# Centring the weights once instead of the tokens in every layer norm

### What does this kernel compute?

```python
def _layernorm(x, axis=-1, eps=1e-05):
    m = jnp.mean(x, axis=axis, keepdims=True)
    v = jnp.var(x, axis=axis, keepdims=True)
    return (x - m) / jnp.sqrt(v + eps)
...
idx = jnp.clip(x[..., None] + offsets, 0, INP_SIZE - 1)     # offsets -4 to 4
h = jnp.einsum('btkh,ohk->bto', emb[idx], W) + b
...
# attention, on y = _layernorm(h)
phase = tanh(tanh(y @ w1.T + b1) @ w2.T + b2) * PI           # for keys and for queries
value = y @ vw.T + vb
mem_real, mem_imag = cumsum(cos(phase_k) * value), cumsum(sin(phase_k) * value)
h = h + sum_k(mem_real * cos(phase_q) + mem_imag * sin(phase_q)) / norm
...
# experts, on y = _layernorm(h)
H = gelu(y @ W1 + b1)
probs = softmax(H @ Wg + bg); e = argmax(probs)
h = h + probs[e] * (H @ Wd[e] + bd[e])
```

### What does the change do?

The rows of the encoder weights (key and query), of the value weights and of the up weights are centred once, by a TensorE product with a matrix `centre` (identity minus 1/64 in each of two diagonal blocks), in round 1. The layer norm then scales the uncentred rows: the mean is not subtracted from the tokens, and the variance is the mean of squares minus the square of the mean, not below zero. ScalarE squares the uncentred rows. The loads of the up weights move from the second set of loads to the first.

```diff
@@ -159,10 +160,10 @@
         window_t = sb("window_t", [P, BLOCKS, GT * P])
         conv_ch = sb("conv_ch", [P, HALF])
         sums = {s: sb(f"sums{s}", [P, GT]) for s in (1, 2)}
-        neg_mean = {s: sb(f"neg_mean{s}", [P, GT]) for s in (1, 2)}
+        mean_square = {s: sb(f"mean_square{s}", [P, GT]) for s in (1, 2)}
+        square_sums = {s: sb(f"square_sums{s}", [P, GT]) for s in (1, 2)}
         variance = {s: sb(f"variance{s}", [P, GT]) for s in (1, 2)}
         rstd = {s: sb(f"rstd{s}", [P, GT]) for s in (1, 2)}
-        centred = {s: sb(f"centred{s}", [P, GT, D]) for s in (1, 2)}
         scaled = sb("scaled", [P, GT, D])
         normed = {s: sb(f"normed{s}", [P, GT, 2, D]) for s in (1, 2)}
         squares = {s: normed[s][:, :, 0, :] for s in (1, 2)}
...
             feature_loads = []
             for r in (0, D):
                 feature_loads += [(kq_raw[r:r + D, 0:D], kw1), (kq_raw[r:r + D, D:P], qw1), (v_raw[r:r + D, 0:D], vw)]
+            feature_loads += [(up_raw[0:D, :], w1), (up_raw[D:P, :], w1)]
...
             def inverse_root(eng, s, g):
-                eng.wait_ge(chain_ln[s], g * LN_STEPS + 6)
+                eng.wait_ge(chain_ln[s], g * LN_STEPS + 5)
                 G.tensor_tensor(rstd[s][:, :], variance[s][:, :], minus_half[:, :], ALU.pow)\
...
-                def square(s, g):
-
-                    eng.wait_ge(chain_ln[s], g * LN_STEPS + 3)
-                    S.activation(squares[s], centred[s][:, :, :], ACT.Square).then_inc(chain_ln[s], 1)
+                def square(s, group, job, j):
+
+                    wait_taken(eng, job, j)
+                    eng.sem_inc(square_begun, 1)
+                    S.activation(squares[s], tiles_of(h_all, group), ACT.Square, scale=D ** -0.5)\
+                        .then_inc(squared[s], 1)
...
                     if i == 1:
-                        square(1, 0)
+                        square(1, 0, "conv_tok", 0)
...
                 if attend:
-                    square(2, i - LAG_ATTEND)
+                    square(2, i - LAG_ATTEND, "retrieved_tok", i)
                 if early(i):
-                    square(1, i)
+                    square(1, i, "conv_tok", i)
...
+            V.memset(centre[0:D, D:P], 0.0).then_inc(s_centre, 1)
+            V.memset(centre[D:P, 0:D], 0.0).then_inc(s_centre, 1)
+            dve.wait_ge(s_ident, 2)
+            for rows in (slice(0, D), slice(D, P)):
+                V.tensor_scalar(centre[rows, rows], ident[rows, rows], -1.0 / D, None, ALU.add).then_inc(s_centre, 1)
...
             def split_feature_weights():
 
-                dve.wait_ge(s_feature_loads, 16 * FEATURE_LOADS)
-                link(V.tensor_copy(kq_hi[:, :], kq_raw[:, :]))
-                V.tensor_tensor(kq_lo[:, :], kq_raw[:, :], kq_hi[:, :].bitcast(fp32), ALU.subtract)\
+                dve.wait_ge(s_centred, 1)
+                link(V.tensor_copy(kq_hi[:, :], bank[7][:, 0:P]))
+                V.tensor_tensor(kq_lo[:, :], bank[7][:, 0:P], kq_hi[:, :].bitcast(fp32), ALU.subtract)\
                     .then_inc(s_weights_ready, 1)
-                link(V.tensor_copy(v_parts[:, 0:D], v_raw[:, 0:D]))
+                link(V.tensor_copy(v_parts[:, 0:D], bank[7][:, P:P + D]))
                 V.tensor_copy(v_parts[:, 2 * D:4 * D], v_raw[:, D:3 * D]).then_inc(s_weights_ready, 1)
-                V.tensor_tensor(v_parts[:, D:2 * D], v_raw[:, 0:D], v_parts[:, 0:D].bitcast(fp32), ALU.subtract)\
+                V.tensor_tensor(v_parts[:, D:2 * D], bank[7][:, P:P + D], v_parts[:, 0:D].bitcast(fp32), ALU.subtract)\
                     .then_inc(s_weights_ready, 1)
...
             def split_ffn_weights():
                 dve.wait_ge(s_ffn_loads, 16 * FFN_LOADS)
-                link(V.tensor_copy(up_hi[:, :], up_raw[:, :]))
-                V.tensor_tensor(up_lo[:, :], up_raw[:, :], up_hi[:, :].bitcast(fp32), ALU.subtract)\
+                link(V.tensor_copy(up_hi[:, :], bank[7][:, P + D:P + D + HIDDEN]))
+                V.tensor_tensor(up_lo[:, :], bank[7][:, P + D:P + D + HIDDEN], up_hi[:, :].bitcast(fp32), ALU.subtract)\
...
-            def norm_centre(eng, s, g):
+            def norm_sums(eng, s, g):
 
                 chain = Chain(eng, chain_ln[s], g, LN_STEPS)
                 h = tiles_of(h_all, g)
                 chain(V.tensor_reduce(sums[s][:, :], h, axis=AX, op=ALU.add))
-                chain(V.tensor_scalar(neg_mean[s][:, :], sums[s][:, :], -1.0 / D, None, ALU.mult))
-                chain(V.tensor_tensor(centred[s][:, :, :], h, over_last(neg_mean[s][:, :], D), ALU.add))
+                chain(V.scalar_tensor_tensor(mean_square[s][:, :], sums[s][:, :], 1.0 / (D * D), sums[s][:, :],
+                                             ALU.mult, ALU.mult))
                 return chain
 
-            def norm_variance(s, chain):
-
-                chain.skip()
-                chain(V.tensor_reduce(sums[s][:, :], squares[s], axis=AX, op=ALU.add))
-                chain(V.tensor_scalar(variance[s][:, :], sums[s][:, :], 1.0 / D, EPS, ALU.mult, ALU.add))
+            def norm_variance(eng, s, g, chain):
+
+                eng.wait_ge(squared[s], g + 1)
+                chain(V.tensor_reduce(square_sums[s][:, :], squares[s], axis=AX, op=ALU.add))
+                chain(V.tensor_tensor(variance[s][:, :], square_sums[s][:, :], mean_square[s][:, :], ALU.subtract))
+                chain(V.tensor_scalar(variance[s][:, :], variance[s][:, :], 0.0, EPS, ALU.max, ALU.add))
 
             def norm_apply(eng, s, g):
 
-                chain = Chain(eng, chain_ln[s], g, LN_STEPS, done=6)
+                chain = Chain(eng, chain_ln[s], g, LN_STEPS, done=5)
                 eng.wait_ge(rstd_ready[s], g + 1)
-                chain(V.tensor_tensor(scaled[:, :, :], centred[s][:, :, :], over_last(rstd[s][:, :], D), ALU.mult))
+                chain(V.tensor_tensor(scaled[:, :, :], tiles_of(h_all, g), over_last(rstd[s][:, :], D), ALU.mult))
                 hi, lo = normed[s][:, :, 0, :], normed[s][:, :, 1, :]
                 chain(V.tensor_copy(hi.bitcast(fp32r), scaled[:, :, :]))
                 V.tensor_tensor(lo, scaled[:, :, :], hi, ALU.subtract).then_inc(normed_ready[s], 1)
...
                 if not conv:
                     picks(0)
                 if attend:
-                    ln = norm_centre(eng, 2, i - LAG_ATTEND)
+                    ln = norm_sums(eng, 2, i - LAG_ATTEND)
                 if conv:
                     picks(0)
                 values()
                 if early(i):
-                    norm_variance(1, ln_early)
+                    norm_variance(eng, 1, i, ln_early)
                 picks(1, 2)
                 if attend:
-                    norm_variance(2, ln)
+                    norm_variance(eng, 2, i - LAG_ATTEND, ln)
...
                     if seq == 0:
                         eng.wait_ge(feature_ready, 2 * (i - LAG_ATTEND) + 2)
+                    if isinstance(i, int) and i == LAG_ATTEND:
+                        eng.wait_ge(s_weights_ready, 4)
...
+                if isinstance(i, int) and i == LAG_FEATURES:
+                    eng.wait_ge(s_feature_loads, 16 * FEATURE_LOADS)
+                    eng.wait_ge(s_centre, 4)
+                    eng.wait_ge(s_edge_cols, 2)
+                    T.matmul(bank[7][:, 0:P], centre[:, :], kq_raw, start=True, stop=True)
+                    T.matmul(bank[7][:, P:P + D], centre[:, :], v_raw[:, 0:D], start=True, stop=True)
+                    T.matmul(bank[7][:, P + D:P + D + HIDDEN], centre[:, :], up_raw, start=True, stop=True)\
+                        .then_inc(s_centred, 1)
...
```

More of the change, by code:

```diff
@@ L125, in build @@
         edge_cols = sb("edge_cols", [D, 2 * (EDGE + KSIZE)])
+        centre = sb("centre", [P, P])
         kq_hi = sb("kq_hi", [P, P], fp32r)
@@ L230, in build @@
         s_ident = sem("s_ident")
+        s_centre = sem("s_centre")
+        s_centred = sem("s_centred")
+        square_begun = sem("square_begun")
+        squared = {s: sem(f"squared{s}") for s in (1, 2)}
         s_zero = sem("s_zero")
@@ L265, in build @@
         chain_setup = sem("chain_setup")
-        LN_STEPS, SOFT_STEPS, ADD_STEPS, SETUP_STEPS = 8, 7, 8, 11
-        ZEROED, CONSTS_EARLY, CONSTS, FEATURE_LOADS, FFN_LOADS = 6, 6, 8, 21, 25
+        LN_STEPS, SOFT_STEPS, ADD_STEPS, SETUP_STEPS = 7, 7, 8, 11
+        ZEROED, CONSTS_EARLY, CONSTS, FEATURE_LOADS, FFN_LOADS = 6, 6, 8, 23, 23
         block = ctx.enter_context(nc.Block())
@@ L355, in _ @@
                 sp.dma_start(dst, src).then_inc(s_feature_loads, 16)
-            ffn_loads = [(up_raw[0:D, :], w1), (up_raw[D:P, :], w1),
-                         (gate_w[:, :, 0:EXPERTS], wg.rearrange("(k p) e -> p k e", p=P)),
+            ffn_loads = [(gate_w[:, :, 0:EXPERTS], wg.rearrange("(k p) e -> p k e", p=P)),
                          (gate_b[0:EXPERTS, :], column(bg)), (gate_b[D:D + EXPERTS, :], column(bg)),
@@ L818, in body @@
                     wait_taken(eng, "conv_tok", i)
```

(6 more changed lines are left out.)

### What did one profiled run look like?

How to read it: one execution, slowest core, us unless ns; L and a number is a source line. 1 busy time by engine, 2 the same in 40 slices (tenths; PEclk the granted TensorE clock), 3 DMA queues, 4 the chain that set the end, 5 groups by cost and what they waited for, 6 DMA issues and landing times.

```text
span 644.2 us, 11075 instructions
## 1 busy us (share of the span) xinstructions
PE 565.6 (88%) x3460; PEld 389.0 (60%) x3460; DVE 514.0 (80%) x1030; ACT 356.4 (55%) x595; POOL 426.6 (66%) x436
## 2 busy tenths in 40 slices
PE   3777789999999989899999989899999989887765
PEld 2445366675757666675757666675757666555543
DVE  3066768797989899797979899797979899797872
ACT  1365676564657566564657566564657565544140
POOL 6553526959687686959587686959587671918356
PEclk9797989999999999999999999999999999999898
DMA  5731313132321403132321403132231400000000
GB/s 143 213 109 53 96 53 97 52 91 73 87 76 36 127 16 98 49 90 73 89 74 37 126 16 103 44 90 73 71 92 39 124 18 1 0 17 1 17 16 17
DMA packets 32889, 43.43 MB, mean 67 GB/s; under 512 B 24422, under 2 KB 24678, under 8 KB 32870
## 3 DMA queue, kind: packets, MB, share of 16 engines
q0 software_dynamic: 10240, 37.76, 20.9%
q1 hardware_dynamic: 22630, 5.43, 3.6%
HBM read 38.98 MB, written 4.19 MB: 67 GB/s over the span
## 4 chain that ended last, share of the span: by engine, by line
POOL 28%; PE 22%; issue 21%; DVE 17%; ACT 10%; DMA 1%; POOLq 1%; DVEq 0%; ACTq 0%
POOL window L420 14%; PE bank L992 6%; POOL add L447 4%; DVE scaled L729 4%; PE bank L962 4%; POOL rstd L436 3%; PE bank L972 3%; POOL add L449 3%; ACT normed_t L494 3%; POOL key_lo L462 2%; DVE normed L732 2%; DVE normed L731 2%; ACT L575 2%; PE bank L946 2%; PE bank L979 2%
## 5 line engine op out<-in xcount | busy, mean ns | idle before, releaser
L420 POOL DMA_INDIRECT window<-in_emb,start x128 | 141.4, 1105 | 42.2 <-issue 40.2
L436 POOL TENSOR_TENSOR rstd<-variance,minus_half 128x8 f32<-128x8 f32 x32 | 54.2, 1692 | 91.7 <-DVE variance L723 91.7
L744 DVE TENSOR_TENSOR picked<-bank,weight 128x512 f32<-128x512 f32 x128 | 85.8, 688 | 33.7 <-PE bank L992 29.9
L992 PE MATMUL bank<-down_hi,act_hi 128*128 128x512 f32 x256 | 108.0, 422 | 3.6 <-DVE picked L744 2.2
L502 ACT ACTIVATE window_t<-bank 128x512 f32<-128x512 f32 (+1 forms) x156 | 87.4, 594 | 41.7 <-PE bank L962 41.5
L962 PE MATMUL bank<-ident,window 128*128 128x128 f32 (+1 forms) x640 | 96.6, 286 | 6.5 <-DMA window<-in_emb,start 3.7
L992 PE MATMUL bank<-down_lo,act_hi 128*128 128x512 f32 x256 | 101.7, 397 | 0.0
L992 PE MATMUL bank<-down_hi,act_lo 128*128 128x512 f32 x256 | 101.7, 397 | 0.0
L447 POOL TENSOR_TENSOR add<-picked 128x512 f32<-128x512 f32 x64 | 89.2, 1393 | 7.9 <-DVE picked L744 7.9
L962 PEld LDWEIGHTS bank<-ident,window 128*128 128x128 f32 (+1 forms) x640 | 77.0, 148 | 20.8 <-DMA window<-in_emb,start 4.2
L972 PE MATMUL bank<-window_t,conv_wt 128*64 128x512 f32 (+1 forms) x320 | 73.9, 608 | 1.5 <-ACT window_t L502 1.5
(11 more groups left out here) (146 smaller groups left out, 1097.9 us busy)
## 6 DMA issues: line engine op xcount, KB each, us to landing
out_h<-result SPq DMA_DIRECT2D x16, 256.0 KB, 2.6
window<-in_emb,start POOLq DMA_INDIRECT x128, 3.9
picked<-in_wd SPq DMA_DIRECT2D x2, 256.0 KB
picked<-in_bd SPq DMA_DIRECT2D x16, 2.0 KB
picked<-in_conv_w SPq DMA_DIRECT2D x1, 144.0 KB
conv_wt<-in_conv_w SPq DMA_DIRECT2D x1, 128.0 KB
picked<-in_w SPq DMA_DIRECT2D x2, 64.0 KB
x_rows<-in_x SPq DMA_DIRECT2D x1, 64.0 KB, 1.8
```

Source lines behind the costliest of these rows:

```text
L420: eng.indirect_dma_start(out=window[:, t, 0:WINDOW], out_offset=None, in_=emb, in_offset=bass.IndirectOffsetOnAxis(ap=start8[:, t:t + 1], ...
L436: G.tensor_tensor(rstd[s][:, :], variance[s][:, :], minus_half[:, :], ALU.pow)\
L744: V.tensor_tensor(picked[:, t, :].rearrange("p (e d) -> p e d", e=EXPERTS), bank[BANK_OF[job]][:, :].rearrange("p (e d) -> p e d", e=EXPERTS),
L992: last = T.matmul(bank[b][:, :], a[:, k, cols], w[:, k, :], start=(k == 0 and n == 0), stop=(k == 1 and n == 2))
```

### What were the times without the change?

| | |
|---|---|
| time, median of 3 runs | 645.74 us (645.12 to 647.32) |
| profiled execution | 645.96 us, span 644.2 us |
| mean granted clock of TensorE | 0.98 |
| busy in the span | PE 565.6 us (88%), DVE 514.0 (80%), POOL 426.6 (66%), ACT 356.4 (55%) |
| chain that ended last, by engine | POOL 28%, PE 22%, issue 21%, DVE 17%, ACT 10% |
| root of norm 1 starts in three rounds of the loop | 302.09, 338.28, 374.46 us |
| centring, L716 (VectorE) | 32 times, 22.2 us in all, 693 ns each |
| sum of squares, L722 (VectorE) | 32 times, 21.7 us in all, 678 ns each |
| variance, L723 (VectorE, 128 x 8) | 32 times, 5.5 us in all, 172 ns each |
| root, L436 (POOL) | 32 times, 54.2 us; idle before it 91.7 us, ended by the variance of L723 |
| the four expert sums of L450 (POOL) in one round | 0.99, 0.46, 0.52 and 0.52 us |

### What was expected?

The prediction took a serial ring of VectorE and GpSimd to bound the steady loop, 36.2 us a round. It summed 645.7 - 6.3 - 1 + 3.5 to about 642 and forecast 642.4 us, 639 to 647 in 8 of 10 cases.

### What happened to the run time?

The edit saved 0.99% of the run time.

| | before | after |
|---|---|---|
| time, median of 7 runs | 645.55 us (643.84 to 647.32) | 638.5 us (637.6 to 641.87) |
| ratio, with its 95% interval | | 0.9901 (0.9873 to 0.9929) |
| profiled execution, and its span | 645.96 us, 644.2 us | 637.6 us, 635.9 us |
| root of norm 2 to root of norm 1, loop | 14.70 us | 14.17 us |
| root of norm 1 to the next root of norm 2, loop | 21.49 us | 21.34 us |

The change made the kernel faster by 1.0%. The ratio is that of the means of the seven runs (645.66 and 639.28 us); by the medians it is 0.9891. First GpSimd's timeline in the round of the loop that answers to the earlier trace rows.

The account below looks back on a forecast made before the run.

Parts of the forecast that it names:

- GpSimd's sum: GpSimd's half of the steady loop: its 128x128 sum, 0.99 us beside VectorE's first-norm centring, gets about 0.4 us a round back.
- The centring of norm 2: VectorE's half of the steady loop: 0.69 us goes, some 0.35 arrives, the new subtraction takes 0.2 back: 0.15 us a round.
- The fill: Start of the kernel: weight splitting and first norm wait for the convolution of iteration 1, shifting everything behind: +3.5 us.
- Behind the loop: The drain exposes two norm chains, each shorter by some 0.5 us: -1 us.
- -6.3 in the loop: Steady loop: both engines' halves of the ring together save 0.5 to 0.55 us a round, over some twelve rounds.
- The rival of the prediction: GpSimd's sum stays slow beside another VectorE instruction, TensorE holds the ring, fill costs 4.5 us: about 648 us; slower 0.15.

### Why was the prediction right in its mechanism and too small in its size?

The forecast was 642.4 us (639 to 647) against 645.7. Measured were 638.5 us against 645.55, ratio 0.9901 (0.9873 to 0.9929). The direction was right and each mechanism it named was there. But the gain, 7.05 us by the medians and 6.4 by the means, was about twice the forecast one (3.3 us): the median lies 0.5 us below the range, while the ratio puts the time at 639.3, just inside.

In what follows "norm 1" is the layer norm before the attention and "norm 2" that before the experts; "root" is GpSimd's inverse root of one of them, and a round is one pass of the loop over eight tiles of 128 tokens. A pick is VectorE's product of one tile's expert outputs with the gate weights; pick 7 is the last of a round and frees the PSUM bank into which TensorE writes "scores 0", the next attention scores.

**The main cause: GpSimd's sum is no longer held up by VectorE's centring.** The loop of the kernel before is set by a ring: VectorE works without a gap up to the variance of norm 2, GpSimd then works without a gap (root, gathers, key_lo, two pairs of expert sums) up to the root of norm 1. Among that work is a sum over 128 x 128 which took 0.99 us beside the centring of norm 1, and takes 0.46 us since the centring is gone; the roots moved from 14.70 to 14.17 us apart. With an unread pass of the same 0.69 us and also two SBUF operands put back in its place, the sum took 0.99 us and the roots stood 14.69 us apart; with a pass as long but with one SBUF operand, 0.46 and 14.20. Beside a pick that writes as much but reads one operand from PSUM the sum also took 0.46, so the size of the output is not what counts. Eleven loop rounds at 0.53 us are 5.8 of the 7.3 us won in the loop. The prediction had this term at 0.4 us a round, estimated from the sum's other durations (0.46 to 0.52); 0.53 was there to be read (0.99 less 0.46). The Trainium skill says the same of the engines in "SBUF — State Buffer", section "Who interferes with whom": a VectorE instruction with two SBUF inputs contends with a GpSimd instruction that reads SBUF, and `tensor_reduce` never does on trn2. The traces agree, 0.99 us against 0.46.

**The centring of norm 2: right.** The prediction said that of its 0.69 us only 0.35 would arrive, since the pick ahead of the variance must then wait for TensorE, and that the new subtraction takes 0.2 back: 0.15 us a round. Measured 0.15 (from the root of norm 1 to the next root of norm 2, 21.49 to 21.34 us), with the pick waiting 0.31 us. With that pass put back alone the same distance grew by 0.33 us, to 21.67: the subtraction's 0.2 us more than before, since it stays in place.

**The fill: the mechanism right, its size mixed with gains that were not counted.** The prediction put the wait of the first norm behind the convolution of round 1 at +3.5 us. With the three centring products moved ahead of that convolution, and nothing else, the kernel took 633.15 us, and every later root came 4.7 us earlier: the delay cost 4.7 us. But from the end of that convolution to the root of norm 1 in round 3 the kernel after needed only 2.0 us more than before (42.54 to 121.64, and 44.09 to 121.17), so 2.7 us were won there beside the delay, mostly in rounds 2 and 3; the prediction counted twelve rounds in all and so gave these two little. How the 2.7 us are made up was not taken apart, and not all of it need be the change's: from 86 to 90 us of the profile of before TensorE's clock was 0.57 and 0.58, where that of after has 1.00, and the distance of the roots across this stretch (85.83 to 106.52 us) is 0.8 us longer than after. Behind the loop 1.4 us were won, where it said 1.

**Put together.** Predicted: -6.3 in the loop, -1 at the end, +3.5 in the fill, -3.8 in all by its own sum. Read from the profiles: -7.3, -1.4 and +2.0, -6.7 in all. So the fill is the term that missed most, by 1.5 us, then the loop, by 1.0. All three terms erred to the same side. Only inside the fill did two errors offset each other, and that was luck: the delay was put 1.2 us too low, and the gains of 2.7 us beside it were not counted. A further 1.55 us of the difference of the two profiled spans is a low clock in the first convolution of the execution before (6.14 instead of 4.51 us for the same matmuls), which belongs to no part of the change: the kernel before with only pick 7 moved did them in 4.51 us.

**The rival of the prediction** (the sum stays slow beside another VectorE instruction, and the fill costs 4.5 us: 648) was right in one half: the delay cost 4.7, though the fill as a whole lost 2.0. The sum did not stay slow, as what now runs beside it is a pick out of PSUM and a reduction.

**A theory of mine that fell.** Between the first runs I held that a second ring, through expert pick 7, the bank of scores 0 and the masking, was tied with GpSimd's and would cost 0.7 us a round when a pass of 0.69 us came back on VectorE. The one-operand pass delayed the scaling by 1.2 us but cost 0.16 us a round, and in the kernel before, with pick 7 done ahead of the variance, the round stayed at 36.18 us. So GpSimd's ring bound the old loop; in the new one VectorE ends its part 0.09 us after GpSimd, and the two are level.

**Open.** Three kernels made from the one after (the two-operand pass back in norm 1, 656.16 us; the same with pick 7 ahead of the variance, 654.02; the one-operand pass, 647.6) were 7 to 11 us slower than eleven times the rise of their full-clock round over that of the kernel after (0.60, 0.55 and 0.16 us) explains. Their profiles show the lower clock in four or five rounds, each after TensorE had stopped for 1.50 to 1.96 us, and in the loop 1.1 to 1.3 us longer for it. That is about 5 to 6 us of an execution, so it doesn't cover all of the gap. The kernel before stops for 1.15 us and the one after for 0.69 without that in their loops. But the length of the stop alone doesn't decide: with the two-operand pass back every loop round from the second on has a stop of 1.79 to 1.82 us, and only four of them fell to the lower clock; and the kernel before with pick 7 ahead stops for 1.54 us and its profiled execution kept the clock in the loop. What else decides was not found, and how much of the change's gain in an average run comes from its shorter stop is open; the median granted clock of the two (0.98 and 0.982) gives no sign of any.

### What carries over to other kernels?

When two engines take turns in a ring, read the durations of the same instruction at its different places on the engine that is behind: one that takes twice as long at one place (here 0.99 against 0.46 us) is being held up by what runs beside it, and taking that away can shorten the ring by the whole hold-up (0.53 us a round here). The busy time itself may be worth much less: 0.69 us a round of one-operand work, put back on VectorE at the same place, lengthened most rounds by 0.16 us. Setup work that feeds the first stage belongs ahead of the long matmuls of the fill; three small products behind a convolution of 4.5 us cost 4.7 us, more than half of what the change won in eleven rounds. But work on an engine that others wait for may hardly lengthen the round and still cost: with that one-operand work put back the median rose by 9 us, and TensorE's clock was lower in some rounds.

### What did the runs show of the hardware that was not expected?

- VectorE's pass with two SBUF operands lengthens GpSimd's issue of an indirect gather too: 1.35 us beside the pass put back in norm 2 (1.36 in the kernel before), 0.95 us in the kernel after, without it. It cost nothing there, as GpSimd then waits 3.86 us for the variance anyway.

```profile
316.36 0.95 POOL L427 DMA_INDIRECT window<-in_emb,start  x1 [0.30 <-issue]
317.62 1.35 POOL L427 DMA_INDIRECT window<-in_emb,start  x1 [0.30 <-issue]
322.83 1.68 POOL L443 TENSOR_TENSOR rstd<-variance,minus_half 128x8 f32<-128x8 f32 x1 [3.86 <-DVE variance L741]
```

- It goes both ways: the scaling of norm 1 (two SBUF operands) takes 1.64 us when it starts just behind the start of GpSimd's 128x512 sum, and 0.68 us when it starts 1.2 us behind the root, as that sum ends. So a late start is mostly made good.
- TensorE's granted clock fell to 0.50 of full speed in loop rounds whose longest stop was 1.50 to 1.82 us, though TensorE was busy nearly all of the rest.
